# A graph layer and a routed expert layer on one core: no filler products in the graph half's drain and in the routing

## The diff under test

The numbers of fillers in WARM, but for the nine at the start of the kernel, become 0, and the call with 3 fillers in the drain goes. WARM[1] stands behind step 17, WARM[2] behind the product that sums the loads, WARM[3] behind the first spread, WARM[4] behind the transpose of the dense weights. The sixth number of WARM was used nowhere.

```diff
-WARM = (9, 11, 4, 2, 1, 1)
+WARM = (9, 0, 0, 0, 0)
@@
                 g = s - 2
-                if is_last(g, GROUPS):
-                    keep_busy(b_q, 3)
                 if live(g):
                     pe.wait_ge(prob_ready, g + 1)
```

## What the kernel has to compute

```python
# x: (64, 128, 128) f32, adj: (64, 128, 128), one layer
def reference(x, adj, ...):
    x = x + gnn(layernorm(x), adj)     # first half
    x = x + ffn(layernorm(x))          # second half

def gnn(x, mask):                      # per graph: 128 nodes, 128 features
    v, q, k = relu(x @ Wv + bv), relu(x @ Wq + bq), relu(x @ Wk + bk)
    att = softmax((q @ k.T) * mask - NEG * (1 - mask))
    return relu(att @ v @ Wo + bo)

def ffn(x):                            # 8 experts, hidden width 256, top 2 for each graph
    logits = mean(x, axis=1) @ Wr + br
    rw = softmax(logits)
    load = rw.sum(axis=0) * N / B      # over all 64 graphs
    rw = softmax(rw * where(load > capacity, capacity / load, 1))
    top_w, top_i = top_k(rw, 2);  top_w = softmax(top_w)
    y = sum over the two picked experts of top_w * (gelu(x @ W1[e] + b1[e]) @ W2[e] + b2[e])
    return layer_norm(y + x) * gamma + beta
```

## The kernel as it stood

| | us |
|---|---|
| median of 3 runs | 280.65 |
| lowest to highest | 280.45 to 280.83 |
| the profiled execution, its own time | 281.67 |
| its span in the profile | 279.5 |
| PE busy | 255.4 (91%) |
| DVE busy | 239.6 (86%) |
| ACT busy | 182.5 (65%) |
| POOL busy | 159.6 (57%) |

### One profiled run, no edit

The page is one execution under the profiler, slowest core; times in us unless marked ns, Lnnn a source line. Parts: engine busy times, 40 slices in busy tenths (PEclk is TensorE's granted clock), DMA queues, the critical chain, the costliest instruction groups (busy, mean ns, idle before and its releaser), DMA issues.

```text
span 279.5 us, 6588 instructions
## 1 busy us (share of the span) xinstructions
PE 255.4 (91%) x1784; PEld 214.3 (77%) x1784; DVE 239.6 (86%) x880; ACT 182.5 (65%) x593; POOL 159.6 (57%) x170
## 2 busy tenths in 40 slices
PE   8689999999999999998869999999999999999970
PEld 6257766766666666676756999999999999999970
DVE  3667999999999999878965247899999999999996
ACT  2358888888888888888322466666666666666630
POOL 4656499777787778863410035555555555555552
PEclk9899999999999999999986799999999999999996
DMA  7721424324142222248010576677786776876212
GB/s 206 195 62 43 131 75 133 96 68 123 41 148 75 77 76 76 77 140 238 38 76 27 171 246 208 206 230 238 223 240 208 233 229 205 251 214 224 80 40 75
DMA packets 50313, 40.13 MB, mean 144 GB/s; under 512 B 3675, under 2 KB 45750, under 8 KB 50278
## 3 DMA queue, kind: packets, MB, share of 16 engines
q1 hardware_dynamic: 48128, 35.83, 40.7%
q10 hardware_dynamic: 2054, 3.68, 5.0%
q0 software_dynamic: 96, 0.20, 0.2%
HBM read 14.90 MB, written 4.23 MB: 68 GB/s over the span
## 4 chain that ended last, share of the span: by engine, by line
PE 54%; DVE 20%; POOL 9%; issue 7%; ACT 6%; DMA 3%; DVEq 0%; POOLq 0%; ACTq 0%
PE bank_q L1051 5%; PE bank_k L1051 5%; PE bank_p L1051 5%; PE bank_s L1062 5%; PE bank_y L1051 5%; PE bank_v L1062 5%; PE bank_w L1062 5%; PE bank_t L1062 4%; DVE var_eps L701 3%; POOL xl L379 3%; DMA x_res<-in_x 3%; ACT prob L468 3%; PE bank_y L926 2%; POOL xl L382 2%; PE bank_q L972 2%
## 5 line engine op out<-in xcount | busy, mean ns | idle before, releaser
L856 DVE SCALAR_TENSOR_TENSOR xl_res<-xl_res,mv,gamma_bc 128x128 f32<-128x128 f32 x64 | 34.8, 547 | 0.0
L429 POOL TENSOR_SCALAR z_var<-mv 128x4 f32<-128x4 f32 (+1 forms) x17 | 3.3, 195 | 53.0 <-DVE mv L849 52.9
L418 POOL TENSOR_TENSOR xl_res<-xl_res,b2bc 128x512 f32<-128x512 f32 x15 | 19.6, 1303 | 21.2 <-DMA b2bc<-bias_scratch 21.2
L379 POOL TENSOR_TENSOR xl<-x_res,neg_mean 128x512 f32<-128x512 f32 x15 | 19.1, 1272 | 21.1 <-issue 11.6
L566 ACT ACTIVATE hT<-bank_q,w_pick 128x128 f32<-128x128 f32 x64 | 18.3, 368 | 16.2 <-PE bank_q L1051 16.2
L866 DVE SCALAR_TENSOR_TENSOR x_res<-xl_res,rstd,x_res 128x128 f32<-128x128 f32 x64 | 28.1, 478 | 0.0
L468 ACT ACTIVATE prob<-score,neg_max 128x128 f32<-128x128 f32 x64 | 25.0, 414 | 1.2 <-DVE neg_max L645 1.2
L391 POOL TENSOR_TENSOR score<-score,neg_mask 128x512 f32<-128x512 f32 x15 | 19.0, 1269 | 10.5 <-DVE score L665 8.8
L566 ACT ACTIVATE hT<-bank_y,w_pick 128x128 f32<-128x128 f32 x64 | 18.3, 368 | 10.3 <-PE bank_y L1051 10.3
L566 ACT ACTIVATE hT<-bank_k,w_pick 128x128 f32<-128x128 f32 x64 | 18.3, 368 | 10.2 <-PE bank_k L1051 10.2
L566 ACT ACTIVATE hT<-bank_p,w_pick 128x128 f32<-128x128 f32 x64 | 18.3, 369 | 9.7 <-PE bank_p L1051 9.7
(11 more groups left out here) (131 smaller groups left out, 762.4 us busy)
## 6 DMA issues: line engine op xcount, KB each, us to landing
w_pick<-w_sb SPq DMA_DIRECT2D x124, 129.0 KB, 2.6
x_res<-in_x SPq DMA_DIRECT2D x16, 256.0 KB, 3.2
adj_sb<-in_adj SPq DMA_DIRECT2D x16, 256.0 KB, 3.3
xl_res<-xl SPq DMA_DIRECT2D x16, 256.0 KB, 2.4
out<-x_res SPq DMA_DIRECT2D x15, 256.0 KB, 3.2
b2bc<-bias_scratch ACTq DMA_DIRECT2D x14, 256.0 KB, 3.7
w_sb<-in_L_ffn_W SPq DMA_DIRECT2D x1, 1024.0 KB, 6.0
b2bc<-bias_scratch SPq DMA_DIRECT2D x1, 256.0 KB, 3.9
```

The costliest lines, as they stand in the source:

```text
L379: nc.gpsimd.tensor_tensor(by_graph(dst), by_graph(group(x_res, g)), each(neg_mean), ALU.add).then_inc(centred[ln], 1)
L418: nc.gpsimd.tensor_tensor(group(xl_res, g), group(xl_res, g), b2bc[:, g % ROWS, :], ALU.add).then_inc(res_ready, 1)
L856: vec.scalar_tensor_tensor(graph(xl_res, b), graph(xl_res, b), mv[:, g % 2, j, 0:1], gamma_bc[:, :], ALU.subtract, ALU.mult).then_inc(z_sc ...
```

## On the chip

Run time went up by 0.83%.

The changed kernel took 282.43 us (median of 9 runs, 280.70 to 284.27), the kernel before 280.26 us beside it. The ratio is 1.0083 with a 95% interval of 1.0045 to 1.0121: slower by 0.8%.

A forecast was written before the change was run, and what follows sets the result against it. Not TensorE but one dependent routing chain over DVE, ACT and PE was taken as the bound, until the expert products set the end. -1.2 + 0.9 + 0.75 gave about +0.45, kept as +0.5 us: 281.2 us, range 279.8 to 282.9.

The forecast's parts named there:

- the clock's return: Behind the routing: without fillers half clock from about 141 to 158 us, perhaps slightly longer; +0.5 us kept in all.
- the fillers of the drain delay nothing: In the drain: the 3 and 11 fillers cost no time, as PE then waited 0.18 and 0.37 us for ACT and POOL.
- the four fillers hold the first spread: In the routing: input ready at 148.50 us, start at 149.56; removing the fillers gains 1.06 us.
- the only large wait by fillers: In the routing: the 1.06 us ahead of the first spread was claimed to be the only large filler wait.
- the single filler ahead of the b_y product: In the routing: this filler holds about 0.15 us more, so 1.2 us comes off in all.
- the column sums and the product behind them: Last xl's column sums (1.05 us) and the product with wr_sb (0.28 us): about 0.9 us more at half clock.
- the bias products go from 1.08 to about 1.7 us: Ahead of the expert products: half clock lengthens the bias products (L1029) from 1.08 to about 1.7 us.
- All slower products behind the first spread: Second spread 0.49 to 0.79 us, bias products, small products 0.1 us: partly covered by DVE, 0.7 to 0.8 us.
- the start of the expert products: End of the routing chain: the gains and losses sum to a start about 0.45 us later.
- a return some 3 us later: Strongest way to a larger loss: full clock comes back some 3 us later, costing about 1.6 us; no chance of its own.

## Afterwards

### Why the prediction was right on the direction and the chain, and short on the clock's return

The forecast was 281.2 us, 0.55 us over before; measured was 282.43, 2.2 us over the 280.26 of before in the same runs, and 2.1 us over it by the means of a second set of runs. The direction was right and the time lies in the stated range, but the loss is four times the forecast one.

Main cause: without its fillers TensorE runs at half clock through the whole end of the drain, the routing and the first expert products, and what that costs is more than the waits that the fillers made. The granted clock was at half (1.2 GHz) from 137.0 to 157.5 us in one trace of the changed kernel and from 141.2 to 161.6, after a stretch at 134.3 to 137.8, in another; before, from 144.5 to 151.4 and 154.8 to 158.2 us. An execution spent 31.5 us at half clock on average (12 executions), and 15.2 with the fillers (33), some 5 us of it behind the last products in both. The Trainium skill, page "TensorE: Matmul & The Clock Gate", section "Part 1: The HAM clock gate", states that the slow level is the engine's default and that activity releases it. By that rule the trace agrees at 137.0 us, where PE had done nothing since 134.4 us. It does not at 154.8 us in the kernel before, where the clock fell although PE was busy in every stretch of 1 us from 152 to 158; there the measurement decides.

This is the sum from the last group's prob transposes (the last group's first products behind its softmax) to the first expert products, in the traces of the kernel before and of the changed one:

| part of the chain, us | before | changed | difference |
|---|---|---|---|
| prob transposes to the column sums of the last xl | 10.82 | 10.82 | 0.00 |
| column sums to the input of the first spread | 5.93 | 6.85 | +0.92 |
| that input to the first spread (the hold) | 1.06 | 0.05 | -1.01 |
| first spread to the b_y product | 3.39 | 3.12 | -0.27 |
| b_y product to the bias products | 0.36 | 0.61 | +0.25 |
| bias products to the expert products | 1.08 | 2.00 | +0.92 |
| sum | 22.64 | 23.45 | +0.81 |

Step by step:

- That the fillers of the drain delay nothing was right. PE waited for ACT and POOL with them and without, and the last transposes of the drain still start when POOL is done. With only these fillers removed the kernel was still slower, by 0.33% (0.01 to 0.65%); its clock fell at 131.4 us and the column sums took 1.87 us.
- That the four fillers hold the first spread (the product that copies the routing's picks to all partitions) by 1.06 us was right. Without them it starts 0.05 us after its input. That this was the only large wait by fillers was not: the two behind it held the second spread by 0.53 us. Of that, and of the single filler ahead of the b_y product (the first product with the dense weights of the experts), 0.27 us came off the chain, against 0.15 us forecast.
- That the column sums and the product behind them cost 0.9 us more was right. They went from 1.05 to 1.87 us and from 0.28 to 0.38 us, together 0.92 us.
- That the bias products go from 1.08 to about 1.7 us was too small. They took 2.00 us from their start to the next products, 0.3 us more. The 1.7 us was the length of an expert product group at half clock (1.71), taken as it was; by the ratio of that group at its two levels (1.71 to 0.89 us, 1.92) the 1.08 would have come to 2.07.
- All slower products behind the first spread were put at 0.75 us, as partly covered by DVE. The last two parts of the table alone lost 1.17 us, and the second spread, slower too, comes on top of them inside the part that gained 0.27.
- So the start of the expert products, forecast to move by +0.45 us, moved by 0.81 and, in the second trace of the changed kernel, 1.01 us, counted from the last group's prob transposes.
- That the clock may come back a little later was kept at next to nothing (+0.5 us in all), with a return some 3 us later, at 1.6 us, as the way to a larger loss. With the bias products this is the step that was mis-sized. Against before the expert products themselves lost 0.15 us in one trace and 0.85 us in the other, where the clock came back 3.8 and 5.2 us after they began, against 3.4 us before.

The two traces give +0.96 and +1.86 us from the prob transposes to the last expert products, 1.4 us on average, and the medians give 2.2 us, whose interval reaches down to 1.3. What lies between is not assigned. The executions without a trace differ from those with one: one trace of the changed kernel had a mean clock of 0.954 where the other 20 of its 21 executions had 0.938 to 0.948, and 11 of 33 executions of before had 0.975 to 0.983, above both of its traces.

Which fillers matter more is not settled. Without the drain's fillers the kernel was slower by 0.33%, without the routing's by 0.53% (0.26 to 0.80%), together 0.86%, against 0.67% and 0.83% in the two measurements of the whole; the intervals overlap. Without the drain's fillers the clock fell at 131.4 us, and with those of the routing in place it came back at 148.4; from the prob transposes to the last expert products that trace is 0.47 us longer than before. Without the routing's fillers the clock fell at 144.9 us, almost as before, and came back only at 158.6, inside the expert products; but that trace is only 0.07 us longer, as the hold that went away made up for the slower products. The 1.5 us that this kernel lost by its times are not shown by its trace, and the stretch of 3.4 us at half clock that some executions have at the start of the kernel, far ahead of the change, is not excluded as a part of them.

That the hold was a price for the clock is shown by a kernel that kept all fillers but two of the four ahead of the first spread. It had no hold there and was slower by 0.78% (0.42 to 1.14%), with the clock at half from 144.3 to 161.4 us. A part of its loss is the work of the remaining fillers at half clock: the two ahead of the second spread held it by 0.96 us. With three of the four, its one trace was 0.78 us shorter from the prob transposes to the last expert products, while no difference can be read from its times (ratio 0.9959 to 1.0028).

### What to carry to other kernels

A filler on TensorE has two prices, and a profile shows only one: the wait that it makes is a row of the trace, the clock that it holds up is in the rows of everything behind it. Before removing one, mark in the windows where the granted clock would fall and come back, and multiply the products between, each by the ratio of its own kind at the two levels, those on a chain of small operations above all. Look for the hold at every product behind a filler, not only at the first. Where the clock comes back differs between executions of the same kernel, so a pair of traces can show half a loss or none (spans of 279.5 and 278.9 us here, where the medians of 280.26 and 282.43 us go the other way): compare distances from a point that the change does not move, and take the size of the loss from many times.

### What the runs showed of the hardware

- A busy PE does not by itself have the full clock. With two fillers ahead of the first spread, PE was busy by the profile almost without a break from 148.96 us, and the clock came back at 161.4 us, 12.4 us later. In the kernel before the clock fell at 154.8 us although PE was busy in every stretch of 1 us from 152 to 158, and came back at 158.2. In the second trace of the changed kernel PE worked at half clock from 134.6 to 137.5 us; the clock came back at 137.8, when that work was over, and was full until 141.2 while PE did nothing.
- Small products are as slow as their weight loads. The eight matmuls of the column sums have one moving column each; at half clock their loads went from 192 to 333 ns (medians) and the group from 1.05 to 1.87 us, 1.8 times.
- Full clock at the start of the expert products was worth nothing in the one trace that had it. There (the drain's fillers alone removed) PE overtook the weight picks, its loads waited 0.29 us for DVE and its products 1.05 us for a DMA, and the expert products took 115.24 us against 115.18 with 3.4 us of half clock in them.
- The start of the kernel draws lots too. Five traces of the eight have a stretch of 3.4 us at half clock between 11 and 15 us, three have none there, with the same code up to that point; the last group's prob transposes then start at 131.4 to 132.8 us in the five, and at 129.7 to 130.3 in the three. The Trainium skill, page "TensorE: Matmul & The Clock Gate", section "Part 1: The HAM clock gate", says that the chip's watch on activity runs free of the kernel's start, which makes the place of a transition differ from run to run; these traces agree, with 0.0 or 3.4 us at half clock there. But PE's own work ahead of it differed as well (busy for 2.62 to 3.01 us between 5 and 10 us in the five, for 3.05 to 4.18 us in the three), so they do not tell the one from the other.
